# First layer's keys: elu written in place in its PSUM bank, low half on VectorE instead of GpSimd

**Trace summary.** How to read it: one execution, slowest core, us unless ns; L and a number is a source line. 1 busy time by engine, 2 the same in 40 slices (tenths; PEclk the granted TensorE clock), 3 DMA queues, 4 the chain that set the end, 5 groups by cost and what they waited for, 6 DMA issues and landing times.

```text
span 589.7 us, 8721 instructions
## 1 busy us (share of the span) xinstructions
PE 550.6 (93%) x2921; PEld 448.6 (76%) x2921; DVE 473.2 (80%) x1042; ACT 322.1 (55%) x615; POOL 292.7 (50%) x324
## 2 busy tenths in 40 slices
PE   3878999999999999999999998999998999999997
PEld 2666888877888787888886766778876788788887
DVE  7888999989999688675998878668758786668985
ACT  6467789778775562212124665556455886423252
POOL 4674777777778515544842692002303673041562
PEclk9799999999999999999999999999999999999989
DMA  9400000000002020113004020000003000020004
GB/s 314 161 2 1 2 1 1 2 2 1 2 0 73 1 71 19 36 37 84 18 15 152 2 71 1 0 1 1 1 2 89 2 0 2 2 89 1 1 20 156
DMA packets 15078, 21.12 MB, mean 36 GB/s; under 512 B 3292, under 2 KB 6032, under 8 KB 15034
## 3 DMA queue, kind: packets, MB, share of 16 engines
q1 hardware_dynamic: 13674, 17.94, 9.6%
q10 hardware_dynamic: 1360, 2.62, 1.3%
HBM read 18.00 MB, written 2.56 MB: 35 GB/s over the span
## 4 chain that ended last, share of the span: by engine, by line
PE 61%; DVE 22%; issue 6%; ACT 5%; POOL 4%; DVEq 1%; ACTq 0%; POOLq 0%
PE p L2244 8%; PE pQ L2364 4%; PE p L2364 4%; PE p L2079 4%; PE pH L2095 3%; PE pQ L2095 3%; POOL qx L1216 2%; PE pH L2256 2%; DVE onehot L1421 2%; PE p L2095 2%; DVE p L1519 2%; PE p L2329 2%; PE pQ L2562 2%; PE pH L2562 2%; PE pQ L2256 2%
## 5 line engine op out<-in xcount | busy, mean ns | idle before, releaser
L1032 POOL TENSOR_TENSOR Loh<-onehot,whl 128x512 fp32r<-128x512 bf16 x85 | 89.4, 1051 | 38.7 <-DVE onehot L1421 37.8
L2244 PE MATMUL p<-G,ATs 128*128 128x512 f32 x300 | 70.5, 391 | 0.0
L1421 DVE TENSOR_SCALAR onehot<-iota_src,srclo 128x128 bf16<-128x128 bf16 x170 | 68.4, 442 | 0.7 <-DVE flagint L1433 0.7
L2244 PEld LDWEIGHTS p<-G,ATs 128*128 128x128 f32 x300 | 55.9, 188 | 11.6 <-issue 0.2
L2079 PEld LDWEIGHTS p<-Roh,Loh 128*128 128x128 f32 x340 | 49.1, 190 | 20.0 <-DVE Roh L1423 7.9
L2079 PE MATMUL p<-Roh,Loh 128*128 128x200 f32 x340 | 51.6, 274 | 6.7 <-DVE AT L1452 5.7
L2095 PE MATMUL pQ<-wsl,xT 128*128 128x512 f32 x168 | 47.4, 411 | 2.8 <-DVE xT L1323 2.8
L2095 PE MATMUL pH<-wsl,xT 128*128 128x512 f32 x168 | 47.3, 411 | 1.0 <-DVE xT L1323 1.0
L580 ACT ACTIVATE away<-iota_key,key 128x200 f32<-128x200 f32 x85 | 38.7, 455 | 16.6 <-PE p L2079 16.5
L582 ACT ACTIVATE Roh<-away,onesf 128x200 fp32r<-128x200 f32 x85 | 39.4, 463 | 2.8
L1050 POOL TENSOR_TENSOR ATs<-AT,ATs 128x1280 fp32r<-128x1280 f32 x10 | 29.9, 2991 | 18.7 <-ACT ATs L649 18.4
(11 more groups left out here) (656 smaller groups left out, 1450.6 us busy)
## 6 DMA issues: line engine op xcount, KB each, us to landing
xb<-in_x SPq DMA_DIRECT2D x9, 256.0 KB, 2.6
out<-nodes SPq DMA_DIRECT2D x9, 256.0 KB
raw<-in_L_mix_w_qkv SPq DMA_DIRECT2D x2, 1024.0 KB, 4.9
wraw<-in_L_mix_w_qkv ACTq DMA_DIRECT2D x2, 512.0 KB, 4.8
wraw<-in_L_mix_w_qkv ACTq DMA_DIRECT2D x1, 1024.0 KB, 8.8
nodes<-in_x SPq DMA_DIRECT2D x1, 1024.0 KB, 10.0
wraw<-in_L_mix_w_qkv SPq DMA_DIRECT2D x1, 1024.0 KB, 12.3
wraw<-in_L_gnn_W SPq DMA_DIRECT2D x1, 1024.0 KB, 14.5
```

The source lines that it names most:

```text
L1032: pool.tensor_tensor(Loh[:, g % SLOTS], o, w, ALU.mult).then_inc(S["oh_pool"], 1)
L1421: ins = v.tensor_scalar(onehot_[:, g % SLOTS, c, :], iota_src[:], srclo[:, 2 * g + c:2 * g + c + 1], None, ALU.is_equal)
L2244: ins = pe.matmul(pG[u][:, :], ATs[:, u, x, s_, :], G[:, y, s_, :], start=(s_ + n == 0), stop=(s_ == T - 1 and n == 2))
```

**Old kernel.**

| | before |
|---|---|
| time, median of 3 runs | 591.13 us (590.19 to 591.77) |
| profiled execution, own time | 591.42 us |
| its span | 589.7 us |
| TensorE busy | 550.6 us (93%) |
| VectorE busy | 473.2 us (80%) |
| ScalarE busy | 322.1 us (55%) |
| GpSimd busy | 292.7 us (50%) |
| mean granted TensorE clock | 0.991 |

**Task.**

```python
xn = _layernorm(x)
x = x + _L0_gnn_ref(xn, edge_index, edge_weight, W, b) + _L0_mix_ref(xn[None], w_qkv, w_out, b_out)[0]
...
def _L0_mix_ref(x, w_qkv, w_out, b_out):
    q, k, v = jnp.split(x @ w_qkv, 3, axis=-1)      # then 8 heads of 64
    q = elu(q) + 1.0
    k = elu(k) + 1.0
    kv = einsum('bhnd,bhnm->bhdm', k, v)
    z = 1.0 / (einsum('bhnd,bhd->bhn', q, k.sum(axis=2)) + 1e-06)
    ...
```

**Modification.**

`k_elu` writes elu(k) + 1 over the product in its PSUM bank, no longer to the SBUF tile `rt`. The high half (ScalarE) and the low half are read from the bank. VectorE makes all ten low halves; in tiles 3 to 9 that stands after the pairs of the values' blocks, and the values' low half comes after two more pairs instead of one. GpSimd no longer makes any. The keys' bank counts as taken out at `k_lo` instead of `k_elu`, and `k_elu(t)` no longer waits for `k_lo(t-1)`. For tile 0 `k_lo` stands before `ln_roots` instead of behind it.

```diff
@@ evicted
-            return S[("k_elu", "v_lo", "q_elu", "h_out")[w]], t + 1
+            return S[("k_lo", "v_lo", "q_elu", "h_out")[w]], t + 1
@@ ScalarE, k_hi
-                act.activation(khl[:, 0, :], rt[:], ACT.Copy).then_inc(S["k_hi"], 1)
+                act.activation(khl[:, 0, :], bank_of[WK, t][:, :], ACT.Copy).then_inc(S["k_hi"], 1)
@@ GpSimd
-            def k_lo(t):
-                pool.wait_ge(S["k_hi"], t + 1)
-                pool.tensor_tensor(khl[:, 1, :], rt[:], khl[:, 0, :].bitcast(F32), ALU.subtract).then_inc(S["k_lo"], 1)
-
...
                 pool.tensor_tensor(Loh[:, g % SLOTS], o, w, ALU.mult).then_inc(S["oh_pool"], 1)
-                for t in range(LAG, T):
-                    if g == min(CP - 1, pairs_by(block_of(t, 2)) + 2):
-                        k_lo(t)
@@ VectorE
             def k_elu(t):
                 v.wait_ge(S["k_er"], 2 * t + 2)
-                if t >= 1:
-                    v.wait_ge(S["k_lo"], t)
-                v.scalar_tensor_tensor(rt[:], bank_of[WK, t][:, :], 1.0, et[:], ALU.add, ALU.max).then_inc(S["k_elu"], 1)
+                v.scalar_tensor_tensor(bank_of[WK, t][:, :], bank_of[WK, t][:, :], 1.0, et[:], ALU.add, ALU.max).then_inc(S["k_elu"], 1)
 
             def k_lo(t):
                 v.wait_ge(S["k_hi"], t + 1)
-                v.tensor_tensor(khl[:, 1, :], rt[:], khl[:, 0, :].bitcast(F32), ALU.subtract).then_inc(S["k_lo"], 1)
+                v.tensor_tensor(khl[:, 1, :], bank_of[WK, t][:, :], khl[:, 0, :].bitcast(F32), ALU.subtract).then_inc(S["k_lo"], 1)
...
             k_elu(0)
+            k_lo(0)
             ln_roots(3, 2, T, small[:, 2, 2:T])
-            k_lo(0)
             v_lo(0)
...
                 k_elu(t)
                 if t + 1 < T:
                     xt_lo(t + 1)
-                pairs_upto(pairs_by(block_of(t, 2)) + 1)
+                pairs_upto(pairs_by(block_of(t, 2)))
+                k_lo(t)
+                pairs_upto(pairs_by(block_of(t, 2)) + 2)
                 v_lo(t)
```

**After the run.** The kernel needs nearly the same time, 0.43% less.

The changed kernel takes 588.08 us (median of 9 runs, 587.65 to 589.65), the kernel before 591.31 us on the same chip (9 runs, 590.18 to 592.97): a ratio of 0.9957, with a 95% interval of 0.9942 to 0.9971. The profiled execution took 589.59 us with a span of 587.8 us, 1.9 us under the span before. Executions of one kernel lie 2 to 3 us apart, the kernel before between 590.0 us at a mean granted clock of 0.994 and 592.7 us at 0.983, the changed one at 587.9 and at 589.6 us with the same 0.988, and the profiled one of the change is at the upper end of its nine.

What follows compares the result with a forecast made beforehand. TensorE and VectorE were taken to share the limit. Per tile 1.09 - 0.68 = 0.41 us of VectorE, over six tiles about 2.5 us, gave 591.13 - 2.5 = 588.6 us, with 585.8 to 591.3 us holding it 8 times in 10.

Steps and rivals of the forecast that it cites:

- GpSimd's subtraction holds up the one-hots: Tile 8: VectorE's two one-hots, beside GpSimd's Loh and keys' low half, take 2.01 us; the next two take 0.92 us.
- GpSimd itself was spared 1.29 us per tile: In seven tiles, GpSimd time freed for Loh by dropping the low half; could bring somewhat more, not in the sum.
- The size of that relief: VectorE's one-hots, per tile: 2.01 - 0.92 = 1.09 us back once GpSimd no longer makes the low half.
- The price of the low half on VectorE: Subtraction added to VectorE per tile: 0.68 us, taken from the values' low half, also read from PSUM.
- The cap: Between 60 and 182 us at most TensorE's 4.61 us of idle time can come back, unless its own order changes.
- freeing the keys' bank later costs nothing: Keys' PSUM bank, freed at the low half: needed again only two products later, so no cost.
- The strongest way to the other side: Denser Loh holds up one-hots anyway: none of 1.09 us back, seven times 0.68 us added, about 593.5 us; slower: 0.12.

**Why the kernel became 0.43% faster, and what the prediction got right and wrong.**

The main cause: in tiles 3 to 9 VectorE's two one-hots of a pair could not go on while GpSimd subtracted (2.01 us instead of 0.92 us in tile 8). Taking that subtraction away shortened the one-hots by 10.9 us over the seven tiles, 1.56 us each, and the same subtraction on VectorE, with its original in PSUM, costs only 0.68 us. Those 0.88 us of VectorE per tile came out as 0.91 us per tile in tiles 3 to 8, 5.44 us in all. In tile 9, 3.76 us were given back. What is left in the profiled executions is 1.9 us; the medians differ by 3.2 us (588.08 us for 591.31 us).

- **That GpSimd's subtraction holds up the one-hots, and that this is where the gain is: right.** With the GpSimd operation put back as work that nobody uses, 2.00 us one-hots stood under it again and the kernel took 594.31 us. That GpSimd itself was spared 1.29 us per tile gains nothing alone: with every low half on VectorE but read from SBUF, GpSimd was spared the same and the kernel took 590.95 us, as before the change (ratio 0.9983 to 1.0017).
- **The size of that relief, put at 1.09 us per tile from one pair: too small.** It measured 1.56 us per tile. The sum counted one pair, by comparing it with a neighbour that was itself held up by a `Loh` (0.92 us). In tile 8 two pairs fell: one from 2.01 to 0.92 us, and the next from 0.92 to 0.41 us, as the low half now runs beside the `Loh` that had held it up.
- **The price of the low half on VectorE, put at 0.68 us after the values' low half: right**, at 0.678 us in the median. It held because the change also leaves the elu in PSUM. Read from the SBUF tile the same subtraction took 1525 ns beside a `Loh` and 0.69 us in tile 2, where GpSimd stood idle. So the writing back to PSUM, which looks like bookkeeping, decides the change: without it nothing is gained.
- **The cap, 4.61 us of idle TensorE between 60 and 182 us: too low.** The six tiles gave 5.44 us. TensorE was idle 119.17 - 112.18 = 6.99 us in them, as they begin at 47 us and not at 60; it is now 3.09 us. So 3.90 us of the gain were idle time; the other 1.54 us came out of TensorE's busy time, which the cap took as fixed (110.64 us for 112.18 us, with the same 675 matmuls).
- **That freeing the keys' bank later costs nothing: wrong, in tile 9.** It holds in the other tiles, where the products rotate over three PSUM banks and two products lie between two uses of one: TensorE never waits for the low half there. The last six products rotate over two banks, so in tile 9 the queries' product came back to the keys' bank after only the values' product and waited 2.04 us for the low half. Behind that wait the granted clock fell to 0.50, which cost another 1.72 us. With tile 9 alone put back to the SBUF tile, wait and half clock were gone, the tile took 17.31 us instead of 20.69 us, and the kernel 586.44 us (ratio to before 0.9875 to 0.9943).
- **The predicted 588.6 us lies 0.5 us from the median partly because two steps missed in opposite directions**: a gain of 5.4 us where 2.5 us were forecast, and a loss of 3.8 us where none was. That is luck. The strongest way to the other side, that the denser `Loh` would hold up the one-hots all the same, did not happen: they fell to 57.5 us in all.

The Trainium skill's page "SBUF — State Buffer" says in its section "Who interferes with whom" that VectorE and GpSimd share a pair of SBUF ports, that the second to come waits until the first is done, and that a VectorE operation takes part in this in its two-port modes or with two inputs in SBUF against a GpSimd operation that reads SBUF. The runs agree: one-hots held to 2.01 us by the subtraction on GpSimd; VectorE's own subtraction beside a `Loh` 1525 ns with two inputs in SBUF, 678 ns with one in PSUM.

**What to carry to other kernels.**

That GpSimd has time to spare does not make an operation on it free: read what the VectorE operations beside it take with and without it, and price the move by the sum over the stage, not by one pair. When such work moves to VectorE, leave one of its inputs in PSUM, or it is held up there in its turn (678 ns against 1525 ns here). When a buffer is freed later, look for its next user at the end of the loop too, where the rotation may be shorter.

**What the runs showed of the hardware beyond that.**

In the changed kernel a single wait of TensorE of 2.04 us, in a tile where it was otherwise busy throughout, was followed by half clock from about 172.7 to 176.2 us (0.68 and 0.96 in the rows of two microseconds at its ends). With the wait taken away the tile was 3.38 us shorter, over one and a half times the wait. A shorter wait does not settle it: in tile 3 all six kernels with a trace have TensorE wait 1.15 to 1.16 us for VectorE at about 57 us, and in two of them (every low half read from SBUF; 24 register moves on GpSimd) the granted clock then fell to 0.50, while in the other four it stayed at 1.00. And 24 register moves on GpSimd between two of its operations added no gap: the idle time ahead of each `Loh` in tile 8 was 0.29 to 0.97 us with them and without.
